# One pass of a four-turn kernel: the turns written out, the experts split over the next turn, the routing weights spread by DMA

## The chip, the cores and the metric

The kernel runs on one core of one Trainium2 chip. The metric is the device time of one execution in microseconds (us), the median of several runs. Engines are named as in the profile: PE (matrix multiplies), PEld (its weight loads), DVE (vector), ACT (activations), POOL (GpSimd), SP (issues the DMAs).

## The reference, cut to what matters

`x` is 8 sequences of 256 tokens of 128 features, `ctx` the same shape.

```
x = x + tanh(g0) * attention(layernorm(x), ctx)          # 16 heads of 8, softmax     ("A")
x = x + tanh(g1) * local_ffn(layernorm(x))               # 2 layers of local attention + FFN
x = x + tanh(g2) * linear_attention(layernorm(x), ctx)   # 16 heads, causal          ("C")
x = x + tanh(g3) * experts(layernorm(x))

experts(x):                                              # per token
    aff  = sigmoid(x @ Wr + br)                          # 32 experts, the top 8 kept
    w    = top8(aff) / sum(top8(aff)), 0 elsewhere       # routing weights, tokens x 32
    h[e] = silu(x @ Wg[e] + bg[e]) * (x @ Wu[e] + bu[e]) # all 32 are computed, 64 wide
    return sum_e w[e] * (h[e] @ Wd[e] + bd[e])  +  the shared expert
```

## The kernel before

The 8 sequences are processed in four turns of two sequences (512 tokens, 4 tiles of 128). Every engine runs the same loop over the turns. Order between engines is set by semaphores (`s_...`), counted up in a turn and cleared at its end; order on an engine is the program's. One turn is, in this order:

- **Front.** The two inputs (`x_tok`, `c_tok`, loaded at the end of the turn before) are transposed on PE (L598), x is normalised, keys and values of the context are projected (L615) and split into three bf16 parts, stacked and transposed (L639), the queries too.
- **A.** `scores_A` (L662) forms scores only to find each row's maximum, which DVE reduces (L1395) and which SP writes as three rows into the stack `lq` (L452). Then the true scores (L689), exp on ACT (L1121), the values (L703), the quotient; the result goes out to DRAM and back in another order (L459, L462) and is added to the stream `xT` (L722, L1430).
- **Local layers** and **C**: the two local layers (projection L758) and the linear attention, whose last addition to the stream is L1623.
- **Routing.** Logits (L993), ACT exp (L1266), then DVE takes the top eight (L1646 to L1664) and splits the weights into three bf16 parts (L1336 to L1342).
- **Experts.** 16 pairs of experts, then the shared one: 128 rows are two experts of 64, the 512 columns are the tokens. Of each pair PE makes the gate (L1007), the up (L1010), and with a selector matrix in bf16 the weights of the two experts spread over 64 rows each (L1014); ACT takes Silu of the gate (L1279); DVE does (up + bias) * silu (L1677) and multiplies by the spread weights, which it reads from PE's bank (L1684); PE accumulates the down product (L1020) in bank 0. Gate, up and weights have two banks each, so pair n + 1 is made while pair n is worked on.
- **End.** The stream gets the experts' sum (L1691), is transposed (L1051), copied out (L1283) and stored (L470). Then a barrier: SP waits for all engines, for the loads and for the store of 256 KB, clears the semaphores and opens the next turn.

PE has eight banks of PSUM; a bank holds 128 x 512 fp32.

Of the kernel before, what the change touches and what calls it, by code (L numbers as in the profile page):

```python
# [21 lines left out]
NB = 2  # L22
# [12 lines left out]
PAIRS = E // 2  # L35
VW = 32
# [9 lines left out]
K_SEL = K_MAX + LH * 128  # L46
K_ALL = K_SEL + PAIRS * 128

# [11 lines left out]
def shape_constants():  # L60
# [39 lines left out]
    for pr in range(PAIRS):  # L100
        for part in range(3):
            for e in range(2):
                at = K_SEL + pr * 128 + e * 64
                k[part * E + 2 * pr + e, at:at + 64] = 1
# [3 lines left out]
def flamingo(nc, a, out):  # L108

    with ExitStack() as ctx:  # L110
# [4 lines left out]
        turn_sems = []  # L115

        def sem(name):
            s = ctx.enter_context(nc.semaphore(name))
            turn_sems.append(s)
            return s  # L120

# [48 lines left out]
        vcol = sb("vcol", [128, V_ALL])  # L170
# [11 lines left out]
        xT = sb("xT", [128, TOK])  # L182
# [26 lines left out]
        w_p = sb("w_p", [128, T, 3, E], BF16)  # L209
        wS = sb("wS", [3 * E, TOK], BF16)  # L210
# [10 lines left out]
        def square(m):  # L221
# [30 lines left out]
        r_e, r_1, aff, rep, w_m, w_t, w_res = (part(3072 + T * E * n, T * E).rearrange("p (t e) -> p t e", t=T)  # L252
                                               for n in range(7))
        sg, up, hm = (part(1024 * n, 1024).rearrange("p (r n) -> p r n", r=2) for n in range(3))
# [48 lines left out]
        s_stored = sem("s_stored")  # L303
        s_turn_open = sem("s_turn_open")
        turn_sems.clear()

        s_end_pe, s_end_act, s_end_dve, s_end_pool = (sem(n) for n in ("s_end_pe", "s_end_act", "s_end_dve", "s_end_pool"))
        s_loaded = sem("s_loaded")
        s_inputs_turned = sem("s_inputs_turned")
        s_context_out = sem("s_context_out")  # L310
        s_stream = sem("s_stream")
        s_centred, s_squared, s_variance = (sem(n) for n in ("s_centred", "s_squared", "s_variance"))
        s_variance_log, s_rstd, s_normal = (sem(n) for n in ("s_variance_log", "s_rstd", "s_normal"))
        s_projected = sem("s_projected")
        s_projection_out = sem("s_projection_out")
        s_split = sem("s_split")

        s_seen_pe, s_seen_act, s_seen_dve, s_seen_pool = (sem(n) for n in ("s_seen_pe", "s_seen_act", "s_seen_dve", "s_seen_pool"))
        s_padded = sem("s_padded")
        s_stacked = sem("s_stacked")  # L320
        s_stack_turned = sem("s_stack_turned")
        s_k_stack_out = sem("s_k_stack_out")
        s_q_stack_out = sem("s_q_stack_out")
        s_a_scores = sem("s_a_scores")
        s_a_max = sem("s_a_max")
        s_max_parts = sem("s_max_parts")
        s_max_turned = sem("s_max_turned")
        s_max_out = sem("s_max_out")
        s_a_max_rows = [sem(f"s_a_max_rows{t}") for t in range(T)]
        s_a_scores_less_max = sem("s_a_scores_less_max")  # L330
        s_a_exp = sem("s_a_exp")
        s_a_values = sem("s_a_values")
        s_a_sums_out = sem("s_a_sums_out")
        s_a_sums_turned = sem("s_a_sums_turned")
        s_a_reciprocal = sem("s_a_reciprocal")
        s_a_normalised = sem("s_a_normalised")
        s_order_written = sem("s_order_written")
        s_order_read0, s_order_read1 = sem("s_order_read0"), sem("s_order_read1")
        s_a_result_turned = sem("s_a_result_turned")
        s_shifted = sem("s_shifted")  # L340
        s_l_projected = sem("s_l_projected")
        s_l_projection_out = sem("s_l_projection_out")
        s_l_squared = sem("s_l_squared")
        s_l_squared_pool = sem("s_l_squared_pool")
        s_l_sums = sem("s_l_sums")
        s_l_bounded = sem("s_l_bounded")
        s_l_log = sem("s_l_log")
        s_l_inverse_norm = sem("s_l_inverse_norm")
        s_l_sine = sem("s_l_sine")
        s_l_cosine = sem("s_l_cosine")  # L350
        s_l_rotated = sem("s_l_rotated")
        s_l_scaled = sem("s_l_scaled")
        s_l_turned = sem("s_l_turned")
        s_l_turned_out = sem("s_l_turned_out")
        NSB = NB * (LH // 4 + LH // 2)
        s_l_scores = sem("s_l_scores")
        s_l_max = sem("s_l_max")
        s_l_scores_less_max = sem("s_l_scores_less_max")
        s_l_exp = sem("s_l_exp")
        s_l_values = sem("s_l_values")  # L360
        s_l_values_out = sem("s_l_values_out")
        s_l_values_turned = sem("s_l_values_turned")
        s_l_reciprocal = sem("s_l_reciprocal")
        s_l_normalised = sem("s_l_normalised")
        s_l_heads_turned = sem("s_l_heads_turned")
        s_l_heads_out = sem("s_l_heads_out")
        s_l_output = sem("s_l_output")
        s_l_output_added = sem("s_l_output_added")
        s_l_affine = sem("s_l_affine")
        s_hidden = sem("s_hidden")  # L370
        s_gelu = sem("s_gelu")
        s_gated = sem("s_gated")
        s_contracted = sem("s_contracted")
        s_layer_added = sem("s_layer_added")
        s_c_query = sem("s_c_query")
        s_c_k_min = sem("s_c_k_min")
        s_c_k_exp = sem("s_c_k_exp")
        s_c_k_feature = sem("s_c_k_feature")
        s_c_outer = sem("s_c_outer")
        s_c_running = sem("s_c_running")  # L380
        s_c_k_running = sem("s_c_k_running")
        s_c_q_min = sem("s_c_q_min")
        s_c_q_exp = sem("s_c_q_exp")
        s_c_q_feature = sem("s_c_q_feature")
        s_c_times_q = sem("s_c_times_q")
        s_c_pool_sum = sem("s_c_pool_sum")
        s_c_summed = sem("s_c_summed")
        s_c_denominator = sem("s_c_denominator")
        s_c_denominator_log = sem("s_c_denominator_log")
        s_c_denominator_inverse = sem("s_c_denominator_inverse")  # L390
        s_c_newton = sem("s_c_newton")
        s_c_quotient = sem("s_c_quotient")
        s_c_quotient_turned = sem("s_c_quotient_turned")
        s_c_quotient_out = sem("s_c_quotient_out")
        s_bias_added = sem("s_bias_added")
        s_c_output = sem("s_c_output")
        s_logits = sem("s_logits")
        s_logits_exp = sem("s_logits_exp")
        s_affinity = sem("s_affinity")
        s_top = sem("s_top")  # L400
        s_weight = sem("s_weight")
        s_weight_parts = sem("s_weight_parts")
        s_weights_turned = sem("s_weights_turned")
        s_weights_out = sem("s_weights_out")
        s_e_gate = sem("s_e_gate")
        s_e_up = sem("s_e_up")
        s_e_weights = sem("s_e_weights")
        s_e_silu = sem("s_e_silu")
        s_e_gated = sem("s_e_gated")
        s_e_weighted = sem("s_e_weighted")  # L410
        s_e_down = sem("s_e_down")
        s_final = sem("s_final")
        s_final_turned = sem("s_final_turned")
        s_final_out = sem("s_final_out")

        turn_range = range(turn_sems[0].num, turn_sems[-1].num + 1)
        assert len(turn_range) == len(turn_sems)
# [6 lines left out]
        def _(sp):  # L424
# [3 lines left out]
            def load(turn):  # L428
                for src, dst in ((a["x"], x_tok), (a["ctx_1024"], c_tok)):
                    sp.dma_start(dst[:, :, :], src.rearrange("(i b) (t p) d -> i p (b t) d", b=NB, p=128)[turn])\  # L430
                      .then_inc(s_loaded, 16)
# [5 lines left out]
            sp.wait_ge(s_loaded, 32)  # L437
            sp.sem_clear(s_loaded)
            sp.sem_inc(s_turn_open, 1)

# [5 lines left out]
            with sp.Fori(0, TURNS) as it:  # L446
                for t in range(T):

                    sp.wait_ge(s_max_out, t + 1)
                    for e in range(2):  # L450
                        rows = mxT[24 * e:24 * e + 24, 128 * t:128 * t + 128]
                        sp.dma_start(qS[64 * e + 48:64 * e + 51, :, 128 * t:128 * t + 128],  # L452
                                     rows)\
                          .then_inc(s_a_max_rows[t], 16)
                for bb, s_back in ((0, s_order_read0), (1, s_order_read1)):

                    sp.wait_ge(s_a_normalised, bb + 1)
                    for t in range(TPB):
# [14 lines left out]
                for s in (s_end_pe, s_end_act, s_end_dve, s_end_pool):  # L473
                    sp.wait_ge(s, 1)
# [1245 lines left out]
```

## Time and profile before

| | us |
|---|---|
| median of 3 runs | 1327.37 (1324.64 to 1338.22) |
| the profiled execution | 1328.78 |
| its span in the trace | 1326.7 |
| busy PE / DVE / ACT / POOL | 1034.8 / 715.6 / 549.7 / 227.0 |
| granted TensorE clock, mean of the span | 0.882 |

All times "at" a moment below are microseconds from the start of that span. A granted clock of 1.00 is TensorE's full speed of 2.4 GHz, 0.50 the half.

### The profile page before, as it was taken

Reading aid. Unit: us, or ns where it says so; the run is one execution under the profiler, and the core shown is the slowest. Engines: PE = TensorE matmul, PEld = TensorE weight load, DVE = VectorE, ACT = ScalarE, POOL = GpSimd, SP = SyncE. Lnnn points to the kernel's source line nnn. Section 1 sums busy time; section 2 is a strip of 40 time slices with the busy share of each in tenths; the row PEclk is TensorE's granted clock in tenths of the full one; section 3 lists DMA queues with packets and bytes.
Section 4 is the critical chain, followed back from the end, with each engine's and each line's share of the span. In section 5 each row is a group of like instructions: output and inputs, shape, how many; then the busy total and the mean of one; then the engine's idle time right before and its main releaser. Section 6 shows DMA issues by size and latency. Waiting matters only on the chain.

```text
span 1326.7 us, 17282 instructions
## 1 busy us (share of the span) xinstructions
PE 1034.8 (78%) x6580; PEld 627.6 (47%) x6580; DVE 715.6 (54%) x1512; ACT 549.7 (41%) x1062; POOL 227.0 (17%) x248
## 2 busy tenths in 40 slices
PE   4668888779766888878966688787895668887798
PEld 3335646534433564643443356464344335655443
DVE  4736374465474737455446373745555556474544
ACT  3454444422444454432245345443224633643332
POOL 4013040210101305030010230403001032131100
PEclk9678989979877998987966699898797869989979
DMA  8120000000001000000000100000000010000000
GB/s 239 40 33 1 1 0 1 1 0 1 11 3 33 1 1 0 1 0 0 1 11 3 32 1 1 0 1 0 0 1 11 8 28 1 1 1 1 0 0 9
DMA packets 51507, 15.87 MB, mean 12 GB/s; under 512 B 36109, under 2 KB 50128, under 8 KB 51408
## 3 DMA queue, kind: packets, MB, share of 16 engines
q1 hardware_dynamic: 50308, 14.42, 4.7%
q8 instruction: 58, 0.95, 0.3%
q14 instruction: 41, 0.34, 0.1%
q10 hardware_dynamic: 972, 0.16, 0.1%
q0 software_dynamic: 128, 0.01, 0.0%
HBM read 12.29 MB, written 2.10 MB: 11 GB/s over the span
## 4 chain that ended last, share of the span: by engine, by line
PE 64%; DVE 21%; ACT 7%; issue 5%; DMA 2%; ACTq 1%; PEldq 0%; SPq 0%; POOL 0%; DVEq 0%
PE bank L758 5%; PE bank L1007 5%; PE bank L1010 5%; PE bank L1020 4%; PE bank L850 4%; DVE mx L1395 3%; PE bank L810 3%; PE bank L836 3%; PE bank L921 3%; PE bank L582 3%; PE bank L881 2%; PE bank L851 2%; PE bank L662 2%; DVE mx L1492 2%; PE bank L703 2%
## 5 line engine op out<-in xcount | busy, mean ns | idle before, releaser
L528 POOL TENSOR_TENSOR arena<-arena,rot 128x256 f32<-128x256 f32 x64 | 51.3, 802 | 550.5 <-ACT arena L1160 550.5
L758 PE MATMUL bank<-w_qkv,hT 128*128 128x512 f32 x192 | 106.6, 702 | 26.3 <-DVE hT L1425 23.7
L1279 ACT ACTIVATE arena<-bank,vcol 128x512 f32<-128x512 f32 (+1 forms) x68 | 46.7, 687 | 143.5 <-PE bank L1007 143.4
L1677 DVE SCALAR_TENSOR_TENSOR arena<-bank,vcol,arena 128x512 f32<-128x512 f32 (+1 forms) x68 | 51.0, 750 | 82.6 <-PE bank L1010 73.6
L1395 DVE TENSOR_REDUCE mx<-bank 128x2 f32<-128x512 f32 x128 | 82.3, 686 | 22.9 <-PE bank L662 22.5
L1121 ACT ACTIVATE PT<-bank 128x512 f32<-128x512 f32 x128 | 70.8, 595 | 39.3 <-PE bank L689 38.6
L758 PEld LDWEIGHTS bank<-w_qkv,hT 128*128 128x128 f32 x192 | 41.3, 225 | 79.1 <-issue 59.1
L1160 ACT ACTIVATE arena<-bank 128x512 f32<-128x512 f32 x64 | 37.9, 593 | 98.2 <-PE bank L758 98.0
L1492 DVE TENSOR_REDUCE mx<-bank 128x2 f32<-128x384 f32 (+1 forms) x96 | 53.2, 597 | 44.8 <-PE bank L810 44.8
L1217 ACT ACTIVATE PT<-bank 128x320 f32<-128x320 f32 x128 | 48.8, 433 | 64.8 <-PE bank L836 64.8
L1007 PE MATMUL bank<-nT,w_g 128*128 128x512 f32 x128 | 71.5, 642 | 0.0
L850 PE MATMUL bank<-PT,lv 128*65 128x192 f32 x256 | 65.4, 337 | 5.5 <-ACT PT L1217 5.5
L1010 PE MATMUL bank<-nT,w_u 128*128 128x512 f32 x128 | 69.3, 624 | 0.0
L1363 DVE TENSOR_TENSOR arena<-arena,qk_in 128x512 f32<-128x512 f32 x64 | 49.9, 821 | 30.6 <-ACT qk_in L1147 30.6
L1505 DVE RECIPROCAL rsum<-bank 128x4 f32<-128x4 f32 x64 | 11.5, 180 | 99.6 <-PE bank L864 98.7
L1020 PE MATMUL bank<-arena,w_d 128*128 128x512 f32 x128 | 65.1, 594 | 0.0
L921 PE MATMUL bank<-nT,w 128*128 128x256 f32 (+1 forms) x192 | 49.3, 394 | 9.1 <-DVE nT L1543 9.1
L542 POOL TENSOR_TENSOR arena<-kv_c 128x1024 f32<-128x1024 f32 x16 | 31.1, 1975 | 147.7 <-PE bank L881 147.7
L703 PE MATMUL bank<-PT,arena 128*32 128x128 f32 x1024 | 47.3, 306 | 11.3 <-ACT oraw L1134 10.6
L790 PE MATMUL bank<-cf,arena 128*128 128x128 f32 x256 | 40.0, 296 | 20.2 <-DVE arena L1363 20.2
L530 POOL TENSOR_TENSOR arena<-arena,rot 128x256 f32<-128x256 f32 x64 | 55.6, 868 | 0.0
L810 PE MATMUL bank<-arena,lq 64*128 64x192 f32 (+1 forms) x512 | 53.7, 345 | 0.0
(224 smaller groups left out, 2176.4 us busy)
## 6 DMA issues: line engine op xcount, KB each, us to landing
w_qkv<-in_L_ffn_wqkv SPq DMA_DIRECT2D x2, 768.0 KB
x_tok<-in_x SPq DMA_DIRECT2D x5, 256.0 KB, 2.9
c_tok<-in_ctx SPq DMA_DIRECT2D x5, 256.0 KB, 3.2
order_dram<-att SPq DMA_DIRECT2D x16, 64.0 KB, 3.7
x_tok<-order_dram SPq DMA_DIRECT2D x8, 128.0 KB, 2.1
out<-o_out SPq DMA_DIRECT2D x4, 256.0 KB, 3.9
cb<-in_c_bf SPq DMA_DIRECT2D x1, 960.0 KB, 7.4
w<-in_L_ffn_w SPq DMA_DIRECT2D x2, 341.0 KB
```

The source lines that it names most:

```text
L530: nc.gpsimd.tensor_tensor(qk_s[:, m, :, h2:LD], qk[:, m, :, 0:h2], tab[:, :, h2:LD].to_broadcast([128, LH, h2]), ALU.mult)\
L703: last = mm(bank[7][32 * ps:32 * ps + VW, 128 * g:128 * g + 128], va[:, 8 * (TPB * (t // TPB) + kt) + 4 * g + ps, e, :], P[:, 128 * ps:128 ...
L758: mm(bank[proj[n % 6]][:, :], hT[:, :, :].rearrange("p b n -> p (b n)")[:, 128 * t:128 * t + 128], w_qkv[:, l, INNER * part:INNER * part + ...
L810: last = mm(o[e][:, w * j:w * j + w], lq[r, p0 + j, q0:q0 + 128], lkT[r, p0 + j, q0 - WIN * t:q0 + 128], start=False, stop=j == per - 1, s ...
L850: mm(o[:, 0:192], lv[:, TPB * bb, h, :], P[:, 0:192], start=True, stop=True)
L921: last = mm(bank[ffb[b][c]][0:w, N * half:N * half + N], w_1[:, l, at:at + w], nT[:, cols(b)], start=True, stop=True)
L1007: mm(bank[2 + 3 * (n % 2)][0:m, :], gw, nT[:, :], start=True, stop=True).then_inc(s_e_gate, 1)
L1010: mm(bank[3 + 3 * (n % 2)][0:m, :], uw, nT[:, :], start=True, stop=True).then_inc(s_e_up, 1)
L1020: mm(bank[0][:, :], w_d[:, n, :], hm[:, n % 2, :], start=False, stop=False).then_inc(s_e_down, 1)
L1121: A(PT[:, n % 4, :, :].rearrange("p a b -> p (a b)"), bank[4 + n % 3][:, :], ACT.Exp, scale=float(DH) ** -0.5).then_inc(s_a_exp, 1)
L1395: V.tensor_reduce(mx[:, t, 8 * e + 2 * pp:8 * e + 2 * pp + 2], bank[n % 3][:, :].rearrange("p (a k) -> p a k", a=2), AX_X, ALU.max).then_i ...
L1492: V.tensor_reduce(mx[:, TPB * bb + t, h0:min(h0 + 2 * per, H):2], bank[mring[n % 4]][:, 0:w * per].rearrange("p (h k) -> p h k", h=per), A ...
```

## The change

1. **Turns.** The loop and its barrier are gone; the four turns are written out and semaphores count on. Of each turn the functions of its stages are kept, so that a turn can call those of the one before. There are two streams `xT`. Input transposes and the first layer norm of turn i + 1 stand in turn i's C, ahead of its logits. Two of the four context projections (those of C) move from the front to between the first `scores_A`.
2. **Experts' arithmetic.** Silu is computed as tanh: ACT does th = tanh(gate / 2 + bias / 2) (the table of Exp holds it, too), DVE does three operations of 128 x 512 in place of two: (gate + bias) * wb (L1911), (th + 1) * that (L1919), (up + bias) * that (L1925).
3. **Routing weights.** The bf16 split and the selector matmul are gone. The weights, transposed to 32 x 512 and halved, are written to DRAM (`w_dram`, L487), and for each pair a DMA of 256 KB reads two of its rows, each for 64 partitions, into one of four buffers `wb` (L494). The transfer for pair n waits until pair n - 4 has read its buffer.
4. **Placement.** The experts of a turn are 35 half steps: even ones a gate, odd ones an up and the down of the pair before. Gate, up and down have one bank each. Two half steps run in the next turn's front, 22 (to step 23) in one block between that front and `scores_A(0)`, one in A, and the last ten between A's last products and `result_A(0)`, beside A's order DMA. The output of a turn is finished in the next turn's A tail. The last turn's experts run alone at the end.
5. **A.** `scores_A` and the true scores have two banks each in place of three; the maxima's rows and the values share one.

The core of the diff (indentation cut):

```diff
-            with sp.Fori(0, TURNS) as it:
+            turns = [pair_turn(i) for i in range(TURNS)]
 ...
+                def weights_written():
+                    sp.wait_ge(s_weights_out, of(s_weights_out, 2))
+                    sp.dma_start(w_dram[:, :], wH[:, :]).then_inc(s_w_written, 16)
+                    sp.wait_ge(s_w_written, of(s_w_written, 16))
+                def weights_spread(n):
+                    if n >= WB:
+                        sp.wait_ge(s_e_gate_weighted, of(s_e_gate_weighted, n - WB + 1))
+                    sp.dma_start(wb[:, n % WB, :], w_dram[2 * n:2 * n + 2, :].unsqueeze(1).to_broadcast([2, I, TOK]))\
+                      .then_inc(s_w_spread[n % WB], 16)
 ...
-                for s in (s_end_pe, s_end_act, s_end_dve, s_end_pool):
-                    sp.wait_ge(s, 1)
-                sp.wait_ge(s_loaded, 32)
-                sp.sem_clear(turn_range)
-                sp.sem_inc(s_turn_open, 1)
 ...
+                    experts(24)
+                    scores_A(0)
+                    scores_A(1)
 ...
+                    back_A(1)
+                    experts(STEPS)
+                    result_A(0)
 ...
-                    mm(bank[4 + 3 * (n % 2)][:, :], cb[0:3 * E, K_SEL + 128 * n:K_SEL + 128 * n + 128],
-                       wS[:, :], start=True, stop=True).then_inc(s_e_weights, 1)
 ...
+                        if n >= 1:
+                            pe.wait_ge(s_e_tanh, of(s_e_tanh, n))
+                            pe.wait_ge(s_e_gate_weighted, of(s_e_gate_weighted, n))
+                        mm(bank[2][0:m, :], w, nT[:, :], start=True, stop=True).then_inc(s_e_gate, 1)
 ...
+                        if n >= 1:
+                            pe.wait_ge(s_e_hidden, of(s_e_hidden, n))
+                        mm(bank[1][0:m, :], w, nT[:, :], start=True, stop=True).then_inc(s_e_up, 1)
+                    if k % 2 and n >= 1:
+                        mm(bank[0][:, :], w_d[:, n - 1, :], hm[:, (n - 1) % 2, :], start=False, stop=False).then_inc(s_e_down, 1)
```

In the fences below, `bank0` to `bank7` are PSUM's banks, and what stands in brackets are the semaphores waited for.

PE in the experts' stage of before (from pair 2 on):

```order
L1007 MATMUL bank2<-nT,w_g 128x512 [waits s_e_silu]
L1010 MATMUL bank3<-nT,w_u 128x512 [waits s_e_weighted]
L1014 MATMUL bank4<-wS,cb 128x512
L1020 MATMUL bank0<-arena,w_d 128x512 [waits s_e_weighted] x2
L1007 MATMUL bank5<-nT,w_g 128x512 [waits s_e_silu]
L1010 MATMUL bank6<-nT,w_u 128x512 [waits s_e_weighted]
```

PE in the changed kernel, the end of the block ahead of the first `scores_A`:

```order
L1106 MATMUL bank2<-nT,w_g 128x512 [waits s_e_gate_weighted,s_e_tanh]
L1113 MATMUL bank1<-nT,w_u 128x512 [waits s_e_hidden]
L1115 MATMUL bank0<-arena,w_d 128x512
L1106 MATMUL bank2<-nT,w_g 128x512 [waits s_e_gate_weighted,s_e_tanh]
L1113 MATMUL bank1<-nT,w_u 128x512 [waits s_e_hidden]
L1115 MATMUL bank0<-arena,w_d 128x512
L722 MATMUL bank3<-arena,lq 128x256 [waits s_q_stack_out,s_k_stack_out,s_second_weights,s_row_parts]
```

The gate waits for the gate before it to be read by ACT and multiplied by DVE, the up for DVE's last operation of the pair before, and `scores_A` (now L722) stands behind all of it.

PE at the end of A before: the values, then the result that waits for the order DMA, then the first products of the local layers.

```order
L703 MATMUL bank7<-PT,arena 32x128 x3
L722 MATMUL bank0<-cf,x_tok 128x128 [waits s_order_read0]
L722 MATMUL bank0<-cf,x_tok 128x128
L582 MATMUL bank0<-xT,cf 128x256 [waits s_stream]
L714 MATMUL bank1<-cf,oraw 128x128 [waits s_a_max,s_a_sums_out]
L714 MATMUL bank1<-cf,oraw 128x128 x3
```

The same place of the changed kernel (of ten half steps the first and the last rows):

```order
L776 MATMUL bank4<-cf,oraw 128x128 x3
L1113 MATMUL bank1<-nT,w_u 128x512 [waits s_e_hidden]
L1115 MATMUL bank0<-arena,w_d 128x512
L1106 MATMUL bank2<-nT,w_g 128x512 [waits s_e_gate_weighted,s_e_tanh]
...
L1115 MATMUL bank0<-arena,w_d 128x512
L1118 MATMUL bank0<-arena,w_ds 128x512 [waits s_e_hidden]
L784 MATMUL bank3<-cf,x_tok 128x128 [waits s_order_read0]
L784 MATMUL bank3<-cf,x_tok 128x128
```

The ten half steps stand between the values and the result (now L784), which had followed them directly.

SP's queue before, from the end of A to the end of the turn:

```order
L462 DMA x_tok<-order_dram 128x2x128 [waits s_order_written]
L430 ISA [waits s_a_result_turned]
L430 DMA x_tok<-in_x 128x4x128
L430 DMA c_tok<-in_ctx_1024 128x4x128
L470 ISA [waits s_final_out]
L470 DMA out_0<-o_out 128x4x128
L476 ISA [waits s_end_pool,s_end_dve,s_loaded,s_end_act,s_end_pe]
```

SP's queue in the changed kernel, from the second turn's order DMAs on:

```order
L469 DMA x_tok<-order_dram 128x2x128 [waits s_order_written]
L494 DMA wb<-w_dram 128x1x512 [waits s_e_gate_weighted] x3
L466 DMA order_dram<-att 128x16x8 [waits s_a_normalised]
L466 DMA order_dram<-att 128x16x8
L469 DMA x_tok<-order_dram 128x2x128 [waits s_order_written]
L476 DMA out_0<-o_out 128x4x128 [waits s_final_out]
L436 DMA x_tok<-in_x 128x4x128 [waits s_a_result_turned]
L436 DMA c_tok<-in_ctx_1024 128x4x128
L487 DMA w_dram<-arena2 32x512 [waits s_weights_out]
L494 DMA wb<-w_dram 128x1x512 [waits s_w_written]
L494 DMA wb<-w_dram 128x1x512 x3
L494 DMA wb<-w_dram 128x1x512 [waits s_e_gate_weighted] x9
```

Spreads 13 to 15 of the turn before stand between the two order DMAs of A, spreads 0 to 12 of this turn behind its write of the weights and ahead of the next maxima's rows. In the built instruction of a spread the source is two rows outermost, each read 64 times, and the destination 128 partitions.

## Rows read from the trace of the kernel before

**Rows 1.** the page: shares of the chain that ended last, by engine

```profile
PE 64%; DVE 21%; ACT 7%; issue 5%; DMA 2%; ACTq 1%; PEldq 0%; SPq 0%; POOL 0%; DVEq 0%
```

**Rows 2.** stages of a turn: PE, PEld, DVE, ACT, POOL busy, clock, DMA share, GB/s

```profile
691.40:733.60 42.20, 28.75 (x457) 15.52 (x456) 24.84 (x53) 21.37 (x43) 0.00 (x0) 0.69 0.05 6
733.60:742.20 8.60, 3.64 (x11) 2.25 (x11) 2.27 (x8) 1.18 (x3) 0.00 (x0) 0.56 0.16 23
950.00:993.00 43.00, 43.00 (x107) 18.35 (x106) 21.87 (x32) 10.31 (x15) 0.00 (x0) 1.00 0.00 1
```

**Rows 3.** the last stream addition of C in the second turn

```profile
L1623 DVE SCALAR_TENSOR_TENSOR xT<-bank,tg,xT x1: 484/484/484, 606.1 to 606.1; 128x256 f32<-128x256 f32 x1
```

**Rows 4.** the timeline from that turn's end to the next turn's first maximum

```profile
663.73 0.88 DVE L1691 SCALAR_TENSOR_TENSOR xT<-bank,tg,xT 128x256 f32<-128x256 f32 x2 [1.31 <-PE bank L1022]
...
670.27 1.08 PE L598 MATMUL bank<-cf,x_tok 128*128 128x128 f32 x4 [5.17 <-issue]
...
692.02 1.29 DVE L1395 TENSOR_REDUCE mx<-bank 128x2 f32<-128x512 f32 x2 [2.52 <-PE bank L662]
```

**Rows 5.** the timeline of the experts, second turn: start, duration, engine, line

```profile
655.03 0.69 ACT L1279 ACTIVATE arena<-bank,vcol 128x512 f32<-128x512 f32 x1 [2.11 <-PE bank L1007]
655.91 1.02 PE L1020 MATMUL bank<-arena,w_d 128*128 128x512 f32 x2
655.94 0.75 DVE L1677 SCALAR_TENSOR_TENSOR arena<-bank,vcol,arena 128x512 f32<-128x512 f32 x1 [1.32 <-PE bank L1010]
...
656.73 0.69 DVE L1684 TENSOR_TENSOR arena<-arena,bank 128x512 f32<-128x512 f32 x1
...
657.82 0.69 ACT L1279 ACTIVATE arena<-bank,vcol 128x512 f32<-128x512 f32 x1 [2.11 <-PE bank L1007]
```

**Rows 6.** the timeline of DVE, third turn: C's end and routing

```profile
936.97 0.48 DVE L1623 SCALAR_TENSOR_TENSOR xT<-bank,tg,xT 128x256 f32<-128x256 f32 x1 [2.26 <-PE bank L981]
942.63 0.23 DVE L1646 TENSOR_SCALAR arena<-arena 128x128 f32<-128x128 f32 x1 [1.03 <-ACT arena L1266]
...
945.71 0.29 DVE L1664 TENSOR_TENSOR arena<-arena,tinv 128x128 f32<-128x128 f32 x1
```

**Rows 7.** the page: DMAs, KB each, us from issue to landing

```profile
x_tok<-in_x SPq DMA_DIRECT2D x5, 256.0 KB, 2.9
order_dram<-att SPq DMA_DIRECT2D x16, 64.0 KB, 3.7
x_tok<-order_dram SPq DMA_DIRECT2D x8, 128.0 KB, 2.1
```

**Rows 8.** DMA packets while two rows of maxima are written, 371 to 376 us

```profile
DMA packets 54, 0.01 MB, mean 2 GB/s; under 512 B 54, under 2 KB 54, under 8 KB 54
...
lq<-mxT SPq DMA_DIRECT2D x2, 6.0 KB
```

**Rows 9.** DMA queues and the output's store, 661 to 671 us

```profile
q1 hardware_dynamic: 528, 0.26, 9.7%
...
out<-o_out SPq DMA_DIRECT2D x1, 256.0 KB, 4.4
```

**Rows 10.** stretches full of loads: columns as in rows 2

```profile
8.00:10.00 2.00, 0.00 (x0) 0.00 (x0) 0.00 (x0) 0.38 (x1) 0.00 (x0) 1.00 0.89 321
16.00:20.00 4.00, 2.39 (x9) 2.03 (x10) 1.96 (x6) 1.70 (x2) 4.00 (x16) 1.00 1.03 341
752.00:753.00 1.00, 0.70 (x2) 0.30 (x2) 0.17 (x1) 0.04 (x1) 0.36 (x1) 1.00 0.63 174
```

**Rows 11.** the timeline at the end of A, third turn

```profile
735.88 0.69 PE L722 MATMUL bank<-cf,x_tok 128*128 128x128 f32 x2 [2.75 <-DMA x_tok<-order_dram]
736.61 0.48 DVE L1430 SCALAR_TENSOR_TENSOR xT<-bank,tg,xT 128x256 f32<-128x256 f32 x1 [7.60 <-PE bank L722]
```

**Rows 12.** the timeline of the last turn

```profile
1262.55 0.48 DVE L1623 SCALAR_TENSOR_TENSOR xT<-bank,tg,xT 128x256 f32<-128x256 f32 x1 [2.26 <-PE bank L981]
...
1321.97 0.88 DVE L1691 SCALAR_TENSOR_TENSOR xT<-bank,tg,xT 128x256 f32<-128x256 f32 x2 [1.31 <-PE bank L1022]
```

More of the change, by code:

```diff
@@ L405, in flamingo @@
[L405 to L417, printed above, removed]
+        s_stored = sem("s_stored", 16)
@@ L482, in _ @@
+            for n in range(WB, PAIRS):
+                turns[TURNS - 1]["weights_spread"](n)
+            turns[TURNS - 1]["store"]()
+            sp.wait_ge(s_stored, 16 * TURNS)
         @block.gpsimd
@@ L612, in context, with var_inputs @@
+                def var_inputs():
+                    for b in range(NB):
+                        var_pe(0, b, 3 + 3 * b)
+                def context(n, to, w):
                     if n >= 2:
[L613 removed]
+                        biased(bank[to][:, :], 128 * (n - 1), 128)
                     for t in range(T):
[L615 removed]
+                        last = mm(bank[to][:, 128 * t:128 * t + 128], cT[:, 128 * t:128 * t + 128], w,
@@ new lines, in front @@
+                def front(before):
+                    context(0, 4, w_a[:, 1, :])
+                    context(1, 5, w_a[:, 2, :])
+                    if before:
+                        before["fill"](2)
+                        before["weights_turned"]()
+                    else:
+                        pe.wait_ge(s_constants_bf16, 16)
+                    pe.wait_ge(s_padded, of(s_padded, 2))
+                    for t in range(T):
+                        if t == 0 and before:
+                            before["weights_copied"]()
+                        if t >= 2:
+                            pe.wait_ge(s_k_stack_out, of(s_k_stack_out, t - 1))
+                        stack_transposed(0, t, (7, 4)[t % 2])
+                    if before:
+                        before["bias_started"]()
+                    pe.wait_ge(s_normal, of(s_normal, NB))
+                    for t in range(T):
+                        last = mm(bank[3][:, 128 * t:128 * t + 128], nT0[:, 128 * t:128 * t + 128], w_a[:, 0, :],
+                                  start=True, stop=True)
+                    last.then_inc(s_projected, 1)
+                    pe.wait_ge(s_projection_out, of(s_projection_out, 1))
+                    for t in range(T):
+                        if t >= 2:
+                            pe.wait_ge(s_q_stack_out, of(s_q_stack_out, t - 1))
+                        stack_transposed(1, t, (5, 6)[t % 2])
@@ new lines, in weights_turned, with weights_copied, bias_started @@
+                def weights_turned():
+                    pe.wait_ge(s_weight, of(s_weight, 5))
+                    for t in range(T):
+                        last = tr(bank[7][0:E, 128 * t:128 * t + 128], w_t[:, t, :], ident)
+                    last.then_inc(s_weights_turned, 1)
+                def weights_copied():
+                    pe.wait_ge(s_weights_out, of(s_weights_out, 2))
+                def bias_started():
+                    pe.wait_ge(s_weights_out, of(s_weights_out, 2))
+                    mm(bank[0][:, :], b_d[:, :], wT[:, :], start=True, stop=False)
@@ new lines, in _ @@
+            turns = [pair_turn(i) for i in range(TURNS)]
+            turns[0]["inputs_turned"]()
+            turns[0]["centre_inputs"]()
+            turns[0]["var_inputs"]()
+            for i in range(TURNS):
+                before = turns[i - 1] if i else None
+                turns[i]["front"](before)
+                turns[i]["attention"](before)
+                turns[i]["local"](before)
+                turns[i]["linear"](turns[i + 1] if i + 1 < TURNS else None)
+            last = turns[TURNS - 1]
@@ L1056, in _ @@
+            last["fill"](2)
+            last["weights_turned"]()
+            last["bias_started"]()
+            last["fill"](STEPS)
+            last["final_turned"]()
         @block.scalar
@@ new lines, in pair_turn @@
+                return dict(inputs_copied=inputs_copied, norm_inputs=norm_inputs, front=front, attention=attention,
+                            local=local, linear=linear, fill=until(step), weights_copied=weights_copied,
+                            final_stored=final_stored)
+            turns = [pair_turn(i) for i in range(TURNS)]
+            act.preload_act_table_set("natural_log_exp_and_others")
+            turns[0]["inputs_copied"]()
+            turns[0]["norm_inputs"]()
+            act.preload_act_table_set("exp_and_others")
@@ L1287, in _ @@
+            for i in range(TURNS):
+                before = turns[i - 1] if i else None
+                turns[i]["front"](before)
+                turns[i]["attention"](before)
+                turns[i]["local"]()
+                turns[i]["linear"](turns[i + 1] if i + 1 < TURNS else None)
+            last = turns[TURNS - 1]
+            last["fill"](2)
+            last["weights_copied"]()
+            last["fill"](STEPS)
+            last["final_stored"]()
         @block.vector
@@ new lines, in inputs_streamed, with front @@
+                def inputs_streamed():
+                    dve.wait_ge(s_inputs_turned, of(s_inputs_turned, 1))
+                    for b in range(NB):
+                        V.tensor_copy(xT[:, cols(b)], bank[3][:, cols(b)]).then_inc(s_stream, 1)
+                def front(before):
+                    dve.wait_ge(s_projected, of(s_projected, 1))
+                    split_stack(0, 0, bank[4][:, :], slice(0, TOK), slice(0, T))
+                    for b in range(NB):
+                        normal(0, b, 3 + 3 * b, nT0)
+                    dve.wait_ge(s_projected, of(s_projected, 3))
+                    for b in range(NB):
+                        split_stack(1, 1 + b, bank[3][:, cols(b)], cols(b), slice(TPB * b, TPB * b + TPB))
+                    if before:
+                        before["fill"](2)
@@ new lines, in final @@
+                def final():
+                    dve.wait_ge(s_e_down, of(s_e_down, PAIRS + 1))
+                    dve.wait_ge(s_bias_added, of(s_bias_added, 2))
+                    for b in range(NB):
+                        V.scalar_tensor_tensor(out=xT[:, cols(b)], in0=bank[0][:, cols(b)], scalar=tg[:, 3:4],
+                                               in1=xT[:, cols(b)], op0=ALU.mult, op1=ALU.add).then_inc(s_final, 1)
+                return dict(inputs_streamed=inputs_streamed, front=front, attention=attention, local=local, linear=linear,
+                            fill=until(step), final=final)
@@ L1698 @@
+            turns = [pair_turn(i) for i in range(TURNS)]
+            turns[0]["inputs_streamed"]()
+            for i in range(TURNS):
+                before = turns[i - 1] if i else None
+                turns[i]["front"](before)
+                turns[i]["attention"](before)
+                turns[i]["local"]()
+                turns[i]["linear"](turns[i + 1] if i + 1 < TURNS else None)
+            last = turns[TURNS - 1]
+            last["fill"](STEPS)
+            last["final"]()
 _OUT = ((B, N, D), "float32")
```

1967 lines of the change are left out of this document (1018 added, 949 removed).

## The prediction, made before the changed kernel had run

> **What bounds the kernel now.** I read the page's chain first [rows 1]: 64% of what ends last is PE and 21% DVE, DMA 2%. Moving work beside other work can therefore gain only where PE itself waits. The stages of a turn [rows 2] show where that is: in the experts PE is busy 43.0 of 43.0 us at a clock of 1.00, in A 28.75 of 42.2 at 0.69. Then the boundary between two turns: the last stream addition of C is at 606.1 [rows 3], the experts end at 663.73, the next inputs reach PE at 670.27, and the first maximum of the next A is reduced at 692.02 [rows 4]. So from 606.1 to that reduction, 85.9 us pass: 57.6 of routing and experts, 6.5 of output, barrier and refill in which nothing is computed, 21.8 of front. I call C's end S and that reduction R, and work out R - S and what follows R; there are three such boundaries and the last turn's end.
>
> **A pair of experts without any limit from DMA.** Before, a pair takes 2.79 us (655.03 to 657.82 [rows 5]), which is PE: three products of about 0.85 and a selector product. After, the selector is gone (2.56 of PE), but with one bank each the chain closes over two pairs: the gate's result reaches ACT 1.1 after its start, tanh takes 0.69, the three DVE operations about 0.75, 0.69, 0.75 [rows 5] with 0.03 between, so `hidden` is ready 4.05 after the gate's start; the next up waits for it and the gate after that starts 0.15 + 1.71 later. Two pairs take 5.91, one 2.95: slightly slower than now, but no disaster.
>
> **The spread of the weights.** Before, the weights came to DVE from a bank. After, each pair needs its own DMA of 256 KB. What would it cost over 16 engines? Full-rate stretches move 321 GB/s at a share of 0.89 and 341 at 1.03 [rows 10], so 256 KB would be 0.8 us and hidden. But how a DMA is divided follows its shape. The store of 128 rows left 528 packets on its queue [rows 9]: 256 KB in pieces of 512 bytes are 512, and 16 remain, one per engine. The two writes of three rows into `lq` left 54 [rows 8]: 2 x 24 pieces of 256 bytes are 48, and 6 remain, three each. A transfer whose outermost size is three ran on three engines. The spread's source is two rows outermost, so I take it to run on two. One engine moves 321/(16 x 0.89) = 22.5, 341/(16 x 1.03) = 20.7 or, in a mixed stretch, 174/(16 x 0.63) = 17.3 GB/s [rows 10]. I take 21.4, between the two full stretches: 262,144 bytes / 2 / 21.4 GB/s = 6.1 us per spread, bounds 5.0 (26 GB/s, for pieces larger than any here) and 7.6 (17.3). That is over twice the pair's 2.95. With four buffers the transfers run back to back, so wherever spreads are needed, the DMA sets the pace.
>
> The Trainium skill, "DMA: Bandwidth & Descriptors", section "Why a DMA increments its semaphore by 16 and not by 1", says that the number of engines is the largest up to 16 that divides the slowest dimension larger than one on both sides. By that rule three rows give three engines, as the trace has it, and two rows two; a source written with 16 or more outermost would give the 0.8 us, and the sum would be that of the first rival below.
>
> **One boundary, S to R.** From C's end to the first routing operation 5.7 us pass, and the weights are ready 3.4 later (936.97, 942.63, 945.71 + 0.29 [rows 6]). The input norm of the next turn now stands ahead of the logits: its transposes are cheap, its three small steps on ACT, DVE and PE I put at 3.9. Transposing and copying the weights takes 3.2. So the halved weights are ready at S + 16.2. Their write of 64 KB takes 2.7 (between 3.7 for 64 KB in small pieces and 2.1 [rows 7]): 18.9. The first spread needs 1.7 of latency (2.1 for 128 KB less 0.4 of transfer [rows 7]) and 6.1: it lands at S + 26.7. The twelfth, number 11, lands 11 x 6.1 later, at S + 93.8. The block ahead of `scores_A` ends with pair 11, whose three DVE operations (2.2) stand before the first maximum: R = S + 96.1, which is **10.2 later than now**. Without the DMA's limit the front would fill with what now waits in it, and the block's eleven pairs start at S + 30.2 and take 32.5: R = S + 63.9, 22.0 earlier. (6.5 of it is the barrier, the rest is the part of the experts that moved behind R and the front's idle time.)
>
> **A, from R on.** The two context projections of C that moved into it are 8 products, 1.6 us, which had been in the front's chain. Two banks for three, and the shared one for rows and values, add waits where PE had none: A's PE is 68% busy, and with a turnaround of 0.1 to 0.2 at 16 steps I put it at 2.0 (bounds 0 and 5). The gate at s = 16 fits into PE's idle time. **+3.6.**
>
> **The tail of A.** Now the result waits for the order DMA only from the last values to the addition at 736.61 [rows 11], some 3.0 us from the last product. After, ten half steps stand between. At 2.95 a pair they and their last DVE operation set the addition 17.45 after the last product: **+14.4**. These half steps take the place of time that is saved before R, which the 22.0 above holds. Then the spreads: numbers 13, 14 and 15 are queued on SP behind the first order DMA, which is issued about R + 42.7 (now R + 41.7; A is 3.6 longer, and the first half's product is two steps earlier). Three of them land at R + 42.7 + 1.7 + 18.3 = R + 62.7, while pair 15 would want its own at R + 55.5. **+7.2.**
>
> One boundary and the A behind it: 10.2 + 3.6 + 14.4 + 7.2 = 35.4. Three: **+106.2**.
>
> **The first turn** has no experts in it: +3.6 in A, less some 2 us since the contexts' projections of C leave its front; 1.6. The barrier at the start costs nothing. Fewer constants (480 KB less of a load that is not awaited last): nothing, or -0.5.
>
> **The last turn.** C ends at 1262.55 [rows 12]; there is no input norm, so the halved weights are ready at about 1274.8, written 1276.9 to 1277.5, and the first spread lands at 1284.4. The sixteenth lands 15 x 6.1 later, at 1375.9. Pair 15 and the shared pair follow (7.7 to the last addition: three DVE operations, the shared pair's gate to hidden, its down), so that the last addition, now at 1321.97 [rows 12], comes at 1383.6, and the span ends 4.7 later, as now, at 1388.3: **+61.6**. Without the DMA's limit it would be +11, from the later first weights and 2.95 for 2.79.
>
> **The sum.** 1328.8 (the profiled execution, its span 1326.7 and 2.1 around it) + 106.2 + 61.6 + 1.6 - 0.5 = 1497.7. The median of the runs shown is 1.4 lower than that execution: **1496 us**. With 5.0 per spread a boundary costs 18.9 (R = S + 82.9, 3.0 earlier than now; the tail loses 3.9 to the spreads), the last turn 44: 1429. With 7.6 it is 57.9 and 85.6: 1588.
>
> **Rivals.**
> *All 16 engines carry a spread* (its destination has 128 rows, as the store's had). Then R = S + 63.9, the tail costs 14.4, A 3.6. The front is sparse at its end and TensorE starts the block at the half clock, as it does A now (0.69 over the stretch [rows 2]), 1.7: -22.0 + 3.6 + 14.4 + 1.7 = -2.3, three times -6.9; the last turn +11; the rest +1.1. Total 1334, less 1.4: 1333, within 1%. The three-row writes' six extra packets speak against it. Chance 0.12.
> *The same, and the dense block keeps the clock up* in A and in the first projections of the local layers, which ran at 0.69 and 0.56 [rows 2]. Half of the half-clock time of that project stage (8.6) and of A's PE time comes back, 6 to 8 per turn: about 1310, faster by over 1%. The mechanism decides only if the spreads are no limit. Chance 0.04.
> *The two engines are slower, or hold others up.* The first three-row writes of the maxima are queued behind the twelfth spread on those same engines, the order DMAs behind 13 to 15's neighbours; loads and the store use all 16, and wait for the slowest two. At 17.3 GB/s and with some 5 us more per turn for the maxima and the result, 1540 to 1600. Chance 0.18.
> *The forecast*: two engines at 20 to 23 GB/s. Chance 0.66.
>
> **How the numbers follow.** A measurement of this kernel tells about 1% (13 us) from no change. Faster: 0.04. Within 1%: the first rival's, 0.10, the rest of it slower. Slower: 0.86. The range leaves out the rivals of 16 engines (0.16) and the far end of the slow one: 1425 to 1590.
>
> **What the profile after would show.** Right: spreads that land 6.1 apart and queue times to match; in the block and in the last turn pairs 6.1 apart with DVE waiting for `wb`'s DMA, PE idle over half the time there; 128 + 2 packets of 2 KB or 512 + 2 of 512 bytes per spread; DMA in the chain at 10% or more; the clock in the block down, since PE rests 3.5 us of each 6.1. The gap from S to R is 96, the last turn 126 long. Wrong at the root: a spread in under 2 us with the pairs 2.95 apart. Wrong in a size: the rate per engine; the input norm's 3.9; A's 2.0. A low clock in the block costs nothing as long as a pair at half clock (5.1 of PE) stays below 6.1; if its chain does not, the result is above the sum.

## The result and the profile after

| | before | after |
|---|---|---|
| median, us | 1327.09 (4 runs, 1324.64 to 1338.22) | 1449.59 (4 runs, 1448.35 to 1451.62) |
| span of the profiled execution | 1326.7 | 1449.8 |
| granted TensorE clock | 0.882 | 0.865 |

The ratio is 1.0907, with a 95% interval of 1.0844 to 1.097: 122 us slower; 1496 had been forecast, in a range of 1425 to 1590.

Read the chain first, as in [rows 1]. The chain of the changed kernel, shares of the span by engine and then by tile and line:

```profile
PE 48%; DVE 21%; DMA 19%; ACT 7%; issue 4%; ACTq 0%; POOL 0%; SPq 0%; DVEq 0%
DMA wb<-w_dram 19%; PE bank L843 4%; PE bank L941 3%; PE bank L901 3%; PE bank L1012 3%; PE bank L927 3%; PE bank L722 2%; PE bank L630 2%; PE bank L765 2%; PE bank L972 2%; PE bank L750 2%; PE bank L942 2%; DVE mx L1721 2%; PE bank L634 2%
```

PE had 64% of it and DMA 2%. Now one DMA, the spread of the weights, has 19% by itself, which is some 275 us of the span. (That is more than the slowdown, since this wait stands where PE's own work stood in the chain before.) The tile `wb` of the changed kernel, with what DVE's first operation of a pair waited for:

```profile
L1911 DVE SCALAR_TENSOR_TENSOR arena<-bank,vcol,wb x64: 648/751/753, 314.9 to 1438.1; 128x512 f32<-128x512 f32 x64
its engine sat idle before it (us, times) until:
  DMA wb<-w_dram: 149.8, 48
```

Of 64 such operations 48 waited for the transfer, 149.8 us in all. One stretch of the last turn, timeline of DVE (start, duration, engine, line, in brackets the idle time before and its releaser):

```profile
1391.21 0.75 DVE L1911 SCALAR_TENSOR_TENSOR arena<-bank,vcol,wb 128x512 f32<-128x512 f32 x1 [2.95 <-DMA wb<-w_dram]
1392.72 0.75 DVE L1925 SCALAR_TENSOR_TENSOR arena<-bank,vcol,arena 128x512 f32<-128x512 f32 x1
1396.42 0.75 DVE L1911 SCALAR_TENSOR_TENSOR arena<-bank,vcol,wb 128x512 f32<-128x512 f32 x1 [2.96 <-DMA wb<-w_dram]
...
1401.64 0.75 DVE L1911 SCALAR_TENSOR_TENSOR arena<-bank,vcol,wb 128x512 f32<-128x512 f32 x1 [2.95 <-DMA wb<-w_dram]
```

The pairs are 5.22 us apart (2.79 in [rows 5]). DMA queues of the same stretch, 1395 to 1405 us:

```profile
DMA packets 250, 0.50 MB, mean 50 GB/s; under 512 B 4, under 2 KB 4, under 8 KB 250
...
q1 hardware_dynamic: 250, 0.50, 13.1%
```

50 GB/s at 13.1% of 16 engines: that is 2.1 engines of 16, all the time. Of the 250 packets 246 are pieces of 2 KB, 128 to a spread (256 KB), and the other 4 are small. In these 10 us two spreads end, so I read the 4 as two completions each, one per engine. Two engines move 262,144 bytes in 5.22 us, 25.1 GB/s each. And the stage windows (columns as in [rows 2]), here the block of the second boundary and the last turn:

```profile
687.00:718.00 31.00, 23.37 (x40) 7.01 (x40) 13.11 (x18) 4.12 (x6) 0.00 (x0) 0.83 0.13 50
1390.00:1420.00 30.00, 17.17 (x34) 5.47 (x34) 13.17 (x18) 4.11 (x6) 0.00 (x0) 1.00 0.13 51
```

In [rows 2] PE was busy 43.0 of 43.0 us in the experts. Here it is busy 75% of the block's stretch, at a granted clock of 0.83, and 57% of the last turn's, at 1.00.

Where the 123.1 us of the span went, with S the last stream addition of C, R the first maximum of the next A, and A0 the first addition of A's result (each from its row in the timeline):

| stretch | before | after | difference | forecast |
|---|---|---|---|---|
| start to S of turn 1 | 279.5 | 282.3 | +2.8 | +1.1 |
| S to R, three boundaries | 85.9, 86.0, 84.1 | 85.6, 84.3, 85.0 | -1.1 | +30.6 |
| R to A0, three | 41.7, 44.6, 42.0 | 67.6, 67.7, 68.0 | +75.0 | +75.6 |
| A0 to the next S, three | 199.0, 200.4, 199.5 | 200.6, 199.7, 198.6 | 0.0 | 0 |
| last S to the end | 64.2 | 110.5 | +46.3 | +61.6 |

### The profile page after: what moved, and what is told of

Same layout as the page of the kernel before. It is cut to its first block, busy times and chain, and to the rows that moved or that the text cites. A ratio compares the mean times of both kernels' runs of the same rounds, so it can differ in the third digit from the quotient of the medians.

```text
span 1449.8 us, 17182 instructions
## 1 busy us (share of the span) xinstructions
PE 1100.3 (76%) x6500; PEld 637.5 (44%) x6500; DVE 768.5 (53%) x1569; ACT 546.0 (38%) x1060; POOL 226.0 (16%) x248
## 4 chain that ended last, share of the span: by engine, by line
PE 48%; DVE 21%; DMA 19%; ACT 7%; issue 4%; ACTq 0%; POOL 0%; SPq 0%; DVEq 0%
DMA wb<-w_dram 19%; PE bank L843 4%; PE bank L941 3%; PE bank L901 3%; PE bank L1012 3%; PE bank L927 3%; PE bank L722 2%; PE bank L630 2%; PE bank L765 2%; PE bank L972 2%; PE bank L750 2%; PE bank L942 2%; DVE mx L1721 2%; PE bank L634 2%; PE bank L896 2%
## 5 line engine op out<-in xcount | busy, mean ns | idle before, releaser
L1911 DVE SCALAR_TENSOR_TENSOR arena<-bank,vcol,wb 128x512 f32<-128x512 f32 x64 | 47.8, 746 | 185.2 <-DMA wb<-w_dram 149.8
L1433 ACT ACTIVATE arena<-bank,vhalf 128x512 f32<-128x512 f32 (+1 forms) x68 | 46.7, 687 | 245.4 <-PE bank L1106 245.4
L572 POOL TENSOR_TENSOR arena<-arena,rot 128x256 f32<-128x256 f32 x64 | 50.7, 793 | 557.0 <-ACT arena L1308 557.0
L1106 PE MATMUL bank<-nT,w_g 128*128 128x512 f32 x128 | 75.4, 672 | 60.6 <-DVE arena L1911 60.4
L1113 PE MATMUL bank<-nT,w_u 128*128 128x512 f32 x128 | 82.7, 733 | 13.2 <-DVE arena L1925 13.2
L1115 PE MATMUL bank<-arena,w_d 128*128 128x512 f32 x128 | 77.3, 690 | 0.0
L722 PE MATMUL bank<-arena,lq 64*128 64x256 bf16 x256 | 53.6, 358 | 20.7 <-DVE mx L1591 20.6
L1106 PEld LDWEIGHTS bank<-nT,w_g 128*128 128x128 f32 x128 | 21.3, 202 | 109.0 <-issue 109.0
L881 PE MATMUL bank<-cf,arena 128*128 128x128 f32 x256 | 39.2, 292 | 21.0 <-DVE arena L1552 21.0
```

Source lines behind the costliest of these rows:

```text
L572: nc.gpsimd.tensor_tensor(qk_s[:, m, :, 0:h2], qk[:, m, :, h2:LD], tab[:, :, 0:h2].to_broadcast([128, LH, h2]), ALU.mult)
L722: last = mm(bank[3 + e][:, 256 * ps:256 * ps + 256], qS[r, p, 128 * t:128 * t + 128], kS[r, p, N * (t // TPB):N * (t // TPB) + N], start=p ...
L1106: mm(bank[2][0:m, :], w, nT[:, :], start=True, stop=True).then_inc(s_e_gate, 1)
L1113: mm(bank[1][0:m, :], w, nT[:, :], start=True, stop=True).then_inc(s_e_up, 1)
L1115: mm(bank[0][:, :], w_d[:, n - 1, :], hm[:, (n - 1) % 2, :], start=False, stop=False).then_inc(s_e_down, 1)
```

## Experiments

Each kernel was timed against the kernel before on one chip (1327.32 us, median of 13 runs). The changed kernel's 1449.59 is the result above, taken when the kernel before had 1327.09.

**Sixteen engines.**

```diff
-                    sp.dma_start(wb[:, n % WB, :], w_dram[2 * n:2 * n + 2, :].unsqueeze(1).to_broadcast([2, I, TOK]))\
-                      .then_inc(s_w_spread[n % WB], 16)
+                    for e in range(2):
+                        sp.dma_start(wb[I * e:I * e + I, n % WB, :],
+                                     w_dram[2 * n + e:2 * n + e + 1, :].to_broadcast([I, TOK]))\
+                          .then_inc(s_w_spread[n % WB], 16)
```

(and the semaphore's counts doubled)

> The changed kernel, but each spread is two DMAs of 128 KB, one per expert: one row of the weights read 64 times into 64 partitions. Nothing else differs; the bytes are the same. Two-engine theory (a spread runs on as many engines as its outermost size lets it; two here): 64 divides by 16, a spread takes 0.8 to 1 us of transfer, no pair waits for it, pairs are 2.95 apart in block and last turn; the first maximum comes about 22 us earlier per boundary than in the kernel before, the tail still 14 to 18 later, the last turn 11 longer: 1333 us (1320 to 1345), 0.92 of the changed kernel. Rival (the spread is slow because the same two rows of DRAM are read 64 times, or because each piece is 2 KB): the pieces and rows are the same, so 1449 stays. Second rival (latency of each DMA with four buffers): twice as many DMAs, 1449 or more.

Measured: 1339.91 us, 1.0096 (1.0064 to 1.0129) of before, inside the expected range. The same bytes in the same pieces from the same rows, over 16 engines, cost 109.7 us less than in the changed kernel. The DMA packets around one spread of the last turn, 1288 to 1292 us:

```profile
DMA packets 160, 0.26 MB, mean 66 GB/s; under 512 B 32, under 2 KB 32, under 8 KB 160
...
q1 hardware_dynamic: 160, 0.26, 20.6%
```

These are the same 128 pieces of 2 KB, but 32 small packets, 16 for each of the two DMAs, where the changed kernel has two per spread. The page of this run, and its tile `wb`:

```profile
PE 59%; DVE 26%; ACT 9%; issue 4%; DMA 1%; ACTq 0%; POOL 0%; DVEq 0%; SPq 0%
```

```profile
L1913 DVE SCALAR_TENSOR_TENSOR arena<-bank,vcol,wb x64: 641/750/753, 313.6 to 1326.1; 128x512 f32<-128x512 f32 x64
its engine sat idle before it (us, times) until:
  ACT arena L1435: 51.0, 57
  PE bank L1108: 21.6, 3
  DMA wb<-w_dram: 7.3, 1
...
DMA to landing us min/median/max: 2.7/2.9/4.4
```

One operation in 64 waits for the DMA, the last turn's first. A DMA lands 2.9 us after its issue (the median). Re-reading rows, 2 KB pieces and a cost per DMA are ruled out as the cause; the shape, which sets the number of engines, is shown. Pairs in the block go from 643.82 to 673.70 in ten, 2.99 each, where 2.95 was worked out. The stretches: S to R 69.9, 68.2, 68.2; R to A0 58.8, 59.9, 59.8; the last turn 74.7. R is 3 us later than the first rival had it with its 1.7 for the clock (S + 65.6), the stretch from R to A0 1 us shorter; three times those 2 us is most of the 7 us between this run and the rival's 1333.

**Three spreads earlier.**

```diff
+                if i > 0:
+                    for n in (13, 14, 15):
+                        turns[i - 1]["weights_spread"](n)
                 turns[i]["order_heads"](0)
-                if i > 0:
-                    for n in (13, 14, 15):
-                        turns[i - 1]["weights_spread"](n)
```

> The changed kernel with spreads 13 to 15 of the turn before queued on SP ahead of the first order DMA instead of behind it; their buffers are free by then. Theory: in the tail pairs 13 to 15 wait for their DMA only because they are queued late; moved ahead they have landed by then and the tail loses what it waits for wb in three boundaries, 4 to 5 us each: 1449.6 - 13 = 1436 (1430 to 1440). Block and last turn keep their 5.2 us per pair. Rival: the order DMA and the tail's own chain set its end, no change, 1449; or the two engines that carry the spreads hold the order DMA's 16 parts back and the tail gets longer, 1455.

Measured: 1427.91 us, 1.0757 (1.0724 to 1.079) of before, 21.7 less than the changed kernel and below the expected range; the theory was right in kind and small by 9. R to A0 is 60.65, 60.69, 60.62, 7.1 less each; S to R (84.5) and the last turn (110.4) stay. In the changed kernel's tail, first boundary, DVE:

```profile
417.08 0.75 DVE L1911 SCALAR_TENSOR_TENSOR arena<-bank,vcol,wb 128x512 f32<-128x512 f32 x1 [3.35 <-DMA wb<-w_dram]
...
422.29 0.75 DVE L1911 SCALAR_TENSOR_TENSOR arena<-bank,vcol,wb 128x512 f32<-128x512 f32 x1 [2.95 <-DMA wb<-w_dram]
...
427.61 0.75 DVE L1911 SCALAR_TENSOR_TENSOR arena<-bank,vcol,wb 128x512 f32<-128x512 f32 x1 [3.06 <-DMA wb<-w_dram]
```

In this run the same three do not wait for it (start, duration, as above):

```profile
413.34 0.75 DVE L1911 SCALAR_TENSOR_TENSOR arena<-bank,vcol,wb 128x512 f32<-128x512 f32 x1 [1.19 <-ACT arena L1433]
...
416.14 0.75 DVE L1911 SCALAR_TENSOR_TENSOR arena<-bank,vcol,wb 128x512 f32<-128x512 f32 x1 [0.54 <-ACT arena L1433]
...
419.31 0.75 DVE L1911 SCALAR_TENSOR_TENSOR arena<-bank,vcol,wb 128x512 f32<-128x512 f32 x1 [0.91 <-ACT arena L1433]
...
421.48 0.36 SPq L469 DMA_DIRECT2D x_tok<-order_dram  x1
```

In this first boundary pair 15 has its weights 6.3 us earlier after R (53.4 for 59.7), and the rest of the tail behind it takes 7.2 us for 7.9. The clock differs there, too: the changed kernel's TensorE had been busy 8.5 of the 15 us before, and was then granted 0.72, in this run 1.00 (columns as in [rows 2]; the changed kernel twice, then this run):

```profile
414.00:429.00 15.00, 8.47 (x19) 2.66 (x17) 5.74 (x8) 2.06 (x3) 0.00 (x0) 1.00 0.25 51
429.00:435.00 6.00, 5.62 (x10) 1.35 (x8) 3.26 (x6) 1.97 (x2) 0.00 (x0) 0.72 0.08 25
```

```profile
420.00:426.00 6.00, 5.01 (x12) 1.18 (x10) 3.95 (x7) 1.97 (x2) 0.00 (x0) 1.00 0.41 47
```

The row at 421.48 shows the rival's mechanism, too, without its price: the two parts of the first order DMA were issued from 403.82 on, and SP could ask for the way back only at 421.48, 17.7 us later, where the kernel before needed 4.7 (399.94 to 404.62). Three spreads stood ahead of it in the queue. The tail's half steps cover that: PE reads the result at 425.62. The changed kernel has the same delay in the second half's order DMA, behind the same three spreads:

```profile
413.20 13.95 SPq L466 DMA_DIRECT2D order_dram<-att  x2
430.38 0.36 SPq L469 DMA_DIRECT2D x_tok<-order_dram  x1
```

**Two buffers in place of four.**

```diff
-WB = 4
+WB = 2
```

> The changed kernel with two buffers wb instead of four, so a spread is asked for only when the pair two before has read its own. Bandwidth theory (two engines, 5.2 us per spread, queued back to back): with two buffers the pace is still close to 5.2, since one transfer runs while the other buffer waits; block and last turn lengthen by at most 1 us per pair, plus what the later order DMA costs in the tail: 1450 to 1490. Latency theory (four in flight make 5.2 out of some 20 us): the pace doubles to 10.4, 1449 + 3 x 35 + 80 = over 1600.

Measured: 1462.02 us, 1.1013 (1.0967 to 1.1058) of before; 12.4 above the changed kernel. The pairs of the last turn stay 5.22 apart (1413.63, 1418.85, 1424.07); S to R is 89.3, 88.9, 90.0, some 4.4 more each, R to A0 and the last turn are as they were. The pace is that of two engines back to back, not a latency shared by four transfers in flight. I take the 4.4 to be what four buffers let the transfers run ahead during the front; no run tests that by itself.

**The half steps inside A.**

```diff
-                    experts(24)
+                    experts(2)
```

(on PE, ACT and DVE, on top of the run with 16 engines; on SP the spreads 4 to 15 stand between the maxima's rows in the order in which they are used)

> As the run with 16 engines, and of the 22 half steps of the block none stands ahead of the first scores: they stand between the steps of A (one per step from step 8 on), with the spreads interleaved on SP accordingly; ten remain in the tail. Theory: A's PE is 68% busy at 0.69 of the clock, DVE and ACT half idle, so the half steps fill its gaps: 32 us leave the time up to the first maximum and A grows from 45 to 58 to 65 us. About 14 us less per boundary than with the block: 1290 (1270 to 1310). Rival: each half step in A waits for DVE and ACT in a row that serve A, one bank each, so A grows by the whole 2.95 per pair or more: 1330 to 1360.

Measured: 1321.0 us, 0.9951 (0.9938 to 0.9963) of before, 18.9 less than with 16 engines in the block. S to R is 35.3, 34.2, 34.0, so 34.3 less; R to A0 is 87.3, 88.8, 88.8, so 28.8 more. It is the only one of the kernels that beats the one before, by 6 us or 0.5%, but it misses the expected 1290 (1270 to 1310): A was expected to grow by 13 to 20 us and took 28.8 for 22 half steps, 1.31 each, which is a half step's own time on PE (1.28). A of the second boundary, the run with 16 engines (columns as in [rows 2]; A lies from 675.9 to 717):

```profile
675.90:690.00 14.10, 10.95 (x52) 5.39 (x53) 9.95 (x20) 1.47 (x3) 1.50 (x1) 0.58 0.01 2
690.00:700.00 10.00, 9.68 (x125) 5.07 (x120) 7.57 (x19) 5.99 (x12) 0.00 (x0) 0.56 0.01 3
700.00:710.00 10.00, 8.56 (x166) 5.25 (x162) 6.50 (x13) 7.88 (x17) 0.00 (x0) 1.00 0.02 4
710.00:717.00 7.00, 6.79 (x125) 4.24 (x123) 0.78 (x4) 5.65 (x11) 0.00 (x0) 1.00 0.28 21
```

and the interleaved run:

```profile
639.00:650.00 11.00, 8.01 (x31) 4.17 (x30) 6.45 (x13) 1.90 (x3) 1.50 (x1) 0.66 0.13 36
650.00:660.00 10.00, 7.48 (x28) 3.15 (x26) 6.85 (x12) 1.56 (x3) 0.00 (x0) 0.91 0.05 17
660.00:712.00 52.00, 50.26 (x490) 22.28 (x491) 35.44 (x69) 26.48 (x50) 0.00 (x0) 0.97 0.21 55
```

A's PE had been busy 36.0 of 41.1 us, not the 68% of [rows 2] on which the expectation rested: the moved context projections and the gate are in it. The gaps left were small, and now PE is busy 50.3 of 52.0 at 0.97 of the clock; only the first 21 us of A keep gaps, 5.5 us. Neither theory holds alone: PE is the bound, not DVE and ACT in a row, and the gaps were nearly full. What was gained is the 0.19 between a half step in the block (1.50) and in A (1.31), 22 times (4.2), and about 1.3 per boundary elsewhere. The clock in A rose as well (0.56 to 0.58 in its first 24 us with the block ahead of it, 0.66, 0.91 and 0.97 in the rows here), and how much of the gain is the clock's no run separates.

In the interleaved run, as in the one with 16 engines (7.70 us at 633.83 there), PE's q projection stands behind the transposes of the k stack, and DVE is idle for it:

```profile
631.14 0.42 DVE L1534 CAST arena<-bank 128x256 bf16<-128x256 f32 x1 [7.69 <-PE bank L711]
```

A kernel with that projection first, one with all half steps in the block, one with two banks each for the last turn, and the interleaving on two engines were not run; what they would give is open.

## Why the prediction was right, and where it was off

**Two engines.** Right, and the cause of the slowdown: 109.7 of the 122.5 us go when the transfer runs on 16. The Trainium skill's rule ("DMA: Bandwidth & Descriptors", "Why a DMA increments its semaphore by 16 and not by 1") and the three-row writes in [rows 8] pointed the same way, and the queue's 13.1% and 2 completions per spread bear it out. By the same rule the edit of the first experiment, 64 outermost, gives 16 engines, and its trace agrees with 16 completions per DMA.

**The rate per engine.** This is the mis-sized term. I took 21.4 GB/s and 6.1 us; it measured 25.1 and 5.22. The lower end of the range (5.0) had been set for larger pieces, and that reason is not borne out: the first experiment moves the same pieces of 2 KB over 16 engines, and there 256 KB at 20.6% of 16 engines for 4 us is 19.9 GB/s per engine. By the same reckoning, bytes over busy time, the changed kernel's two engines have 24.0. So the rate of [rows 10] was about right for 16 engines at once, and two alone were faster; why is open. With 5.22 the working gives R = S + 18.9 + 1.7 + 12 x 5.22 + 2.3 = S + 85.5 (measured 85.6, 84.3, 85.0), and a last turn of +47 (measured +46.3). So nearly the whole miss of 46 us lies in this term: 12 spreads x 0.88 in each boundary (32) and 16 in the last turn (14). Put through the tail's working, too, 5.22 gives a total of some 1443; the 7 that are missing to 1449.6 are the tail's, below.

**S to R.** The structure held: the twelfth spread's landing sets R. Pairs 1 to 4 of the block use what was fetched during the front, and from the fifth on each waits for its own spread. That is also why the barrier's 6.5 us and the hidden front brought nothing: the time saved ahead of the block was waited for inside it. One piece was wrong and did not matter here: without the limit R is at S + 68.7, not 63.9. DVE's first operation of the experts stands behind its split of q, which waits 7.69 us for PE (the row above). With the transfer as the limit that is hidden. With 16 engines I take it to be the larger part of the late R, but no run tests it.

**A.** I had +3.6; the first turn, whose A has no experts, is 43.5 against 41.9, so +1.5. My 2.0 for the shared banks was too much (0 was its lower bound), as far as the first turn's A tells.

**The tail.** Forecast +21.6, measured 67.7 - 42.8 = 25.0, less 1.5 of A: +23.5. Its parts: 16.7 - 1.5 = 15.2 without a limit from DMA (run with 16 engines; I had 14.4), 7.1 for the late three spreads (the second experiment; I had 7.2 at 6.1 us each, and by my own working only some 4.5 at 5.22), and 1.2 that neither experiment accounts for. Pair 15 had its weights at R + 59.7, near the 60.1 of the working with 5.22; but it wanted them at R + 53.4 (second experiment), not R + 55.5, and the lower clock behind it cost another 0.7. So that 7.2 came out right was luck: the errors cancelled. The working also took a wrong moment: R + 41.7 is the addition A0 and not the order DMA, which the kernel before issued at R + 34.6 and read back at R + 39.2 (399.94 and 404.62, with R at 365.38). In the changed kernel the three spreads were asked for from R + 41.3 on.

**The last turn.** +46.3: of it 10.5 remain with 16 engines (forecast 11), 35.8 are the transfer's. Of the 10.5, 5.4 are the way of the first weights through DRAM (DVE's first operation of the experts at 16.3 after S, 10.9 before), 3.3 the slower pace from the first pair to the sixteenth (46.8 for 43.6), and the rest, 1.8, comes behind the last pair. The forecast's 1284.4 for the first spread does not follow from its own terms (1276.9 to 1277.5, 1.7 and 6.1 give 1284.7 to 1285.3), which is under 1 us.

**The signs.** DMA's share of the chain, the packets of a spread and the lower clock in the block (0.83) came as forecast. PE idle over half the time did not: it was idle 25% of the block's stretch and 43% of the last turn's, where the clock was 1.00.

**The rivals.** 16 engines: it did not happen, but made by hand it cost 1339.9, 1% slower than before; the placement and the new arithmetic by themselves gain nothing, since the tail pays back (16.7 per boundary) what the front saves (17). The clock: not seen; the stage behind A took what it took before (A0 to S, 199.6 and 199.6). Spreads that hold others up: they did hold the order DMA of the second half (413.20 to 430.38, 17.2 us for 4.7), but the addition A0 does not wait for it, and A0 to S stayed as it was.

## What to carry to other kernels

Before a load is moved from an engine to a DMA, look at the outermost size of both its sides: one with two rows outermost gets two engines, however wide the destination, and 256 KB then take 5.2 us; over 16 engines each half landed 2.9 us after its issue, and no pair but one waited. Splitting it into one DMA per row, each with 64 partitions outermost, was worth 110 us here. Work that is moved "beside" an engine's other work gains only the gaps that engine truly has in the changed kernel; in A they were 12%, not 32%, and 22 moved half steps brought 5.5 us per boundary.

## What the runs showed of the hardware

Each of two DMA engines moved 25.1 GB/s in pieces of 2 KB read again and again from two rows of DRAM (24.0 by its busy time), more than the 22.5 of the best mixed stretch before; each of 16 moved 19.9 by its busy time with the same pieces from the same rows. From the issue of the order DMA to its reading back, with three two-engine transfers ahead of it in the queue, 17.7 us passed (second experiment), where the kernel before has 4.7. TensorE's granted clock was 0.56 to 0.58 for the first 24 us of A after a dense block (the run with 16 engines, 675.9 to 700); with the half steps in A it was 0.66 in the first 11 us, 0.91 in the next 10 and 0.97 after that.
